# Attention scores as 32x64 tiles, and the values of four batches in one burst, in a fused adapter and attention kernel

## What was changed

Scores: the block-diagonal queries are gone. The transposed queries are copied by VectorE in one instruction, and each batch's scores are four matmuls on 32x64 tiles, one to a key head (32 rows of contraction, 64 columns for 2 heads x 32 tokens), into two PSUM banks, two column halves in each. The mask is two matmuls of 160 columns in place of one of 320. Values: the four batches of a group are multiplied in one burst in the group's batch k = 0, two groups later, with the new keys' values right behind. The output rows, the queries' transposes and the three transposes and sums of new probabilities stand in batch k = 2. The transposes of the group's own keys join a step and are copied by ScalarE. `x3` transposes go two tiles at a time, all copied by VectorE. The last two stores of keys become one, the square root for a pair of tiles stands ahead of the next copy on ScalarE, and ScalarE adds the diagonals of the two gathered tables ahead of the mask's preparation.

```diff
-K_PARTS = (slice(0, 2), slice(2, 4), slice(4, 6), slice(6, 7), slice(7, 8))
+K_PARTS = (slice(0, 2), slice(2, 4), slice(4, 6), slice(6, 8))
...
-        qbd = sb("qbd", [P, 2, HH * BT, G, T])
+        queries = sb("queries", [P, 2, BT, HH, T])
...
+        S_ps = [two.rearrange("p (q k) -> p q k", q=2)[:, :, 0:KEYS] for two in (two_banks[0][:, :], two_banks[1][:, :])]
+        step_ps = [bank[4], bank[5]]
+        PTn_ps = bank[6][:, 0:HH * P]
+        rsum_ps = bank[6][:, HH * P:2 * HH * P]
+        O_ps = bank[7][:, 0:BT * HH * T].rearrange("p (b n) -> p b n", b=BT)
+        qT_ps = bank[7][:, 0:HH * P].rearrange("p (h k) -> p h k", h=HH)
+        res_ps = bank[7][:, HH * P:HH * P + D]
...
+                if m % BT == 2 and m + 2 < B:
+                    first = (m + 2) % 8
+                    nc.scalar.copy(ring[:, first:first + BT, STEP_W:],
+                                   step_ps[m % 2][:, STEP_W:STEP_W + P].rearrange("p (b t) -> p b t", b=BT))
...
+            def queries_out(g):
 
                 dve.wait_ge(p_qT, g + 1)
                 if g >= 2:
                     dve.wait_ge(p_s, BT * (g - 1))
...
+                nc.vector.tensor_copy(queries[:, g % 2, :, :, :].rearrange("p j h t -> p h j t"),
+                                      qT_ps.rearrange("p h (j t) -> p h j t", j=BT)).then_inc(v_queries, 1)
...
-                nc.tensor.matmul(S_ps[n % 2], sel_sb[:, j, :], free(bad[:, g, :], (0, HH), (1, KEYS)), start=True, stop=False)
-                for h in range(HH):
-                    last = nc.tensor.matmul(S_ps[n % 2][:, h, :], qbd[:, g % 2, BT * h + j, :, :].rearrange("p g t -> p (g t)"),
-                                            ring[:, n % 8, HH * WINDOW:], start=False, stop=(h == HH - 1))
+                for q in range(2):
+                    nc.tensor.matmul(S_ps[n % 2][:, q, :], sel_sb[:, j, :], bad[:, g, :], start=True, stop=False)
+                for k in range(G):
+                    rows = slice(HD * k, HD * k + HD)
+                    half = slice(HH * T * (k % 2), HH * T * (k % 2) + HH * T)
+                    last = nc.tensor.matmul(S_ps[n % 2][half, k // 2, :], queries[rows, g % 2, j, :, :].rearrange("p h t -> p (h t)"),
+                                            ring[rows, n % 8, HH * WINDOW:], start=False, stop=True)
                 last.then_inc(p_s, 1)
...
+            def values(g):
+
+
+                pe.wait_ge(a_step, BT * g + 8)
+                if g >= 1:
+                    pe.wait_ge(v_res, g)
+                pe.wait_ge(v_queries, min(g + 3, TILES))
+                for j in range(BT):
+                    n = BT * g + j
+                    for k in range(G):
+                        cols = slice(HH * T * k, HH * T * k + HH * T)
+                        nc.tensor.matmul(O_ps[HD * k:HD * k + HD, j, :], hist[:, n, KW + HD * k:KW + HD * k + HD],
+                                         ring[:, (n + 4) % 8, cols], start=(j == 0), stop=False)
                 pe.wait_ge(a_ptn, g + 1)
                 pe.wait_ge(v_ptn, g + 1)
                 for k in range(G):
+                    last = nc.tensor.matmul(bank[7][HD * k:HD * k + HD, 0:BT * HH * T],
                                             qkv[:, g, QW + KW + HD * k:QW + KW + HD * k + HD],
+                                            PTbd[:, g % 2, k, :, :].rearrange("p b n -> p (b n)"), start=False, stop=True)
                 last.then_inc(p_o, 1)
...
+            for n in range(B):
                 g, k = divmod(n, BT)
+                scores(n)
                 if n == 0:
                     step_in(-1)
+                step_in(n)
+                if k == 0 and g >= 2:
+                    values(g - 2)
+                if k == 2:
+                    if g >= 2:
+                        rows_out(g - 2)
+                    if g + 1 < TILES:
+                        queries_in(g + 1)
+                    if g >= 1:
+                        new_probs_in(g - 1)
+                if n in (0, 2):
+                    x3_in(2 + n // 2)
+            step_in(B)
+            step_in(B + 1)
+            values(TILES - 2)
+            new_probs_in(TILES - 1)
             rows_out(TILES - 2)
+            values(TILES - 1)
             rows_out(TILES - 1)
```

More of the change, by code:

```diff
@@ L82 @@
                   ("adapter", 1), ("order", RUNS * B), ("in_block", 2 * BLOCK),
-                  ("ring", WINDOW), ("ends", ENDS), ("group", P), ("t_eye", T), ("behind", 1),
+                  ("ring", WINDOW), ("ends", ENDS), ("group", P // 2), ("ht_eye", HH * T), ("behind", 1),
                   ("q_scale", HD), ("k_scale", HD), ("scaling", 1)):
@@ L150, in sem @@
             return ctx.enter_context(nc.semaphore(name))
-        bank = [ctx.enter_context(nc.psum_tensor(f"bank{i}", [P, 512], F32)) for i in range(8)]
+        two_banks = [ctx.enter_context(nc.psum_tensor(f"banks{i}", [P, 1024], F32)) for i in range(4)]
+        bank = [two_banks[i // 2][:, 512 * (i % 2):512 * (i % 2) + 512] for i in range(8)]
         cst = sb("cst", [P, CONST_W])
@@ L306, in cond_resid_kernel @@
         C_ps = bank[2][:, 0:D]
-        z_ps = bank[3]
+        z_ps = bank[3][:, :]
         x1_ps = [[bank[i][:, 0:D] for i in two] for two in ((4, 5), (6, 7), (2, 3), (4, 5))]
@@ L310, in cond_resid_kernel @@
         x3T_ps = [bank[i][:, 0:D].rearrange("p (c n) -> p c n", c=C) for i in (3, 2)]
-        x3_ps = [bank[5][:, 0:D], bank[6][:, 0:D]]
+        x3_ps = [bank[i].rearrange("p (i c n) -> p i c n", i=2, c=C) for i in (6, 3, 6, 6)]
         kv_ps = [bank[i][:, 0:2 * KW] for i in (5, 6, 7)]
         q_ps = [bank[i][:, 0:QW] for i in (0, 1, 2)]
[L315 to L326, removed]
+        S_ps = [two.rearrange("p (q k) -> p q k", q=2)[:, :, 0:KEYS] for two in (two_banks[0][:, :], two_banks[1][:, :])]
[5 more added lines that the diff above has]
+        res_ps = bank[7][:, HH * P:HH * P + D]
         block = ctx.enter_context(nc.Block())
@@ L445, in _ @@
                 nc.scalar.activation(diagonal, diagonal, ACT.Identity, bias=1.0).then_inc(ready, 1)
+            act.wait_ge(v_shift, 1)
+            for i in range(TILES):
+                nc.scalar.activation(ends[:, i, :], cv("ends"), ACT.Identity, bias=shifted[:, i:i + 1]).then_inc(a_ahead, 1)
             act.wait_ge(p_C, 1)
@@ L451, in _ @@
             nc.scalar.activation(cossin[:, :, 1, :], ang[:], ACT.Sin).then_inc(a_sin, 1)
+            act.wait_ge(v_shift, 2)
+            for i in range(TILES):
+                nc.scalar.activation(bad[:, i, BLOCK:WINDOW], cv("ring")[:, BLOCK:], ACT.Relu, scale=-1.0,
+                                     bias=still_bad[:, i:i + 1]).then_inc(a_bad, 1)
             for k in range(PAIRS):
@@ L476, in _ @@
                     j = i - 1
+                    if j >= 2 and j % 2 == 0:
+                        k_root(j // 2 - 1)
                     act.wait_ge(p_kv, i)
@@ L492, in _ @@
                 nc.scalar.copy(qkv[:, j, 0:QW], q_ps[j % 3]).then_inc(a_qraw, 1)
+                if j == 0:
+                    k_root(3)
                 act.wait_ge(a_qraw, j + 1)
                 nc.scalar.activation(sq[:, j, :], qkv[:, j, 0:QW], ACT.Square).then_inc(a_qsq, 1)
-                if j == 0:
-                    k_root(4)
                 if j == 3:
@@ L518, in exps @@
                     nc.scalar.activation(Pr[:, n % 8, h, :], S_ps[n % 2][:, h, :], ACT.Exp, bias=negmax[:, n % 4, h:h + 1],
[L519 to L532, removed]
+                                         accum_out=esum[:, g % 2, BT * h + j:BT * h + j + 1]).then_inc(a_exp, 1)
             def new_probs_out(g):
@@ L538, in new_probs_out @@
                 if g >= 2:
-                    act.wait_ge(p_o, BT * (g - 1))
-                    act.wait_ge(v_o, g - 1)
+                    act.wait_ge(p_o, g - 1)
                 elif g == 0:
@@ L545, in new_probs_out @@
                     rows = slice(T * j, T * j + T)
-                    last = nc.scalar.copy(PTbd[rows, g % 2, :, j, :, :], PTn_by_head(rows))
+                    last = nc.scalar.copy(PTbd[rows, g % 2, :, j, :], PTn_ps[rows].rearrange("p (g n) -> p g n", g=G))
                 last.then_inc(a_ptn, 1)
             q_root(1)
-            qbd_out(0)
             q_root(2)
-            for i in range(X3_ON_ACT):
-                act.wait_ge(p_x3, i + 1)
-                nc.scalar.copy(x1[:, i, :], x3_ps[i % 2]).then_inc(a_x3, 1)
             step_out(-2)
@@ L558, in _ @@
             step_out(-1)
-            for n in range(B + 7):
+            for n in range(B + 3):
                 g, k = divmod(n, BT)
@@ L564, in _ @@
                     step_out(n)
-                if k == 2 and g + 1 < TILES:
-                    qbd_out(g + 1)
                 if k == 2 and 1 <= g <= TILES:
@@ L760, in _, with x3_out @@
             q_sums(2)
-            def qbd_out(g):
+            def x3_out(two):
+                dve.wait_ge(p_x3, two + 1)
+                nc.vector.tensor_copy(x1[:, 2 * two:2 * two + 2, :].rearrange("p i n -> p (i n)"),
```

(151 more changed lines are left out.)

62 lines of the change are left out of this document (19 added, 43 removed).

## The computation

```python
B, T, D, G, HH, HD, WINDOW = 32, 32, 256, 4, 2, 32, 128
x = x + L0(x); x = x + L1(x); x = x + L2(x)
q, k, v = x @ Wq.T, x @ Wk.T, x @ Wv.T          # 8, 4, 4 heads of 32
q, k = rope(rms(q), pos), rope(rms(k), pos)      # pos = kv_lens + t
k_blocks[blk, :, off] = k; v_blocks[blk, :, off] = v
k_all, v_all = k_blocks[block_tables], v_blocks[block_tables]
scores = einsum("bghtd,bgsd->bghts", q, k_all) * SCALE
allowed = (kpos <= pos) & (kpos > pos - WINDOW)
p = softmax(where(allowed, scores, -inf))
o = einsum("bghts,bgsd->bghtd", p, v_all)
out = x + o @ Wo.T
```

## Baseline

| | before |
|---|---|
| median of 3 executions | 120.14 us (119.83 to 121.18) |
| the profiled execution's own time | 119.78 us |
| its span in the trace | 117.8 us |
| TensorE (PE) busy | 106.8 us, 91%, 926 instructions |
| TensorE weight loads (PEld) | 79.4 us, 67% |
| VectorE (DVE) busy | 91.9 us, 78% |
| ScalarE (ACT) busy | 83.1 us, 71% |
| GpSimd (POOL) busy | 68.3 us, 58% |
| chain of waits that ended last | PE 51%, DMA 13%, ACT 11%, issue 11%, DVE 10% |

### Its profile

One profiled execution on the slowest core, in us unless ns is written; L12 is line 12 of the kernel. 1 busy time (PEld: TensorE's weight loads), 2 busy tenths in 40 slices (PEclk: granted clock), 3 DMA queues, 4 the chain that ended last, 5 costly groups with the idle time before them and its releaser, 6 DMA issues.

```text
span 117.8 us, 3188 instructions
## 1 busy us (share of the span) xinstructions
PE 106.8 (91%) x926; PEld 79.4 (67%) x926; DVE 91.9 (78%) x270; ACT 83.1 (71%) x295; POOL 68.3 (58%) x70
## 2 busy tenths in 40 slices
PE   6999999999999956668798999999999999999970
PEld 2453676789988824657676786887777878877550
DVE  5597999897789997598678798688997766865741
ACT  4008748567886998575898697896878987979510
POOL 8557677767763077777777777677777710000000
PEclk9999999999999999999999999999999999999999
DMA  3998669744587221321222122121313320000102
GB/s 81 419 361 232 248 179 222 229 130 125 147 245 228 77 77 26 93 64 46 77 55 68 38 68 72 33 68 44 100 38 81 89 60 0 24 29 0 45 0 89
DMA packets 11696, 12.69 MB, mean 108 GB/s; under 512 B 5777, under 2 KB 9530, under 8 KB 11552
## 3 DMA queue, kind: packets, MB, share of 16 engines
q1 hardware_dynamic: 8176, 5.58, 16.8%
q0 software_dynamic: 3072, 4.87, 15.1%
q10 hardware_dynamic: 432, 2.05, 4.4%
HBM read 13.65 MB, written 2.52 MB: 137 GB/s over the span
## 4 chain that ended last, share of the span: by engine, by line
PE 51%; DMA 13%; ACT 11%; issue 11%; DVE 10%; POOL 2%; SPq 0%; POOLq 0%; ACTq 0%; DVEq 0%
PE bank L1052 10%; PE bank L975 5%; PE bank L1108 5%; PE bank L1033 5%; PE bank L1050 4%; PE bank L1091 4%; DMA cst<-const 3%; PE bank L960 3%; PE bank L1076 3%; DMA w_rows<-early 3%; DMA hist<-new_rows,patch_idx 3%; PE bank L1068 3%; ACT early L518 3%; DMA early<-w_rows 2%; PE bank L1029 2%
## 5 line engine op out<-in xcount | busy, mean ns | idle before, releaser
L413 POOL DMA_INDIRECT hist<-new_rows,patch_idx x32 | 33.3, 1041 | 9.8 <-issue 9.2
L518 ACT ACTIVATE early<-bank,negmax 128x160 f32<-128x160 f32 x64 | 24.6, 390 | 10.8 <-DVE negmax L788 9.5
L399 POOL DMA_INDIRECT hist<-cache,hist_idx x22 | 21.6, 981 | 7.7 <-issue 6.4
L1052 PE MATMUL bank<-early,qbd 128*128 128x160 f32 x128 | 22.6, 299 | 0.0
L788 DVE TENSOR_REDUCE negmax<-bank 128x2 f32<-128x320 f32 x32 | 15.7, 489 | 8.1 <-PE bank L1052 6.9
L1052 PEld LDWEIGHTS bank<-early,qbd 128*128 128x128 f32 x128 | 19.4, 192 | 0.6
L508 ACT COPY early<-bank 128x384 f32<-128x384 f32 (+2 forms) x36 | 15.8, 442 | 0.8 <-issue 0.5
L518 ACT ACTIVATION_READ_ACCUMULATOR early<-bank,negmax 128x1 f32 x64 | 12.6, 197 | 0.0
L405 POOL DMA_INDIRECT qkv<-new_rows,patch_idx x8 | 8.4, 1050 | 7.0 <-DMA new_rows<-qkv 4.8
L1033 PE MATMUL bank<-cst,early 128*128 128x128 f32 x64 | 12.3, 274 | 0.0
L1029 PE MATMUL bank<-cst,hist 128*128 128x128 f32 x32 | 8.9, 279 | 2.9 <-DMA hist<-new_rows,patch_idx 2.8
(11 more groups left out here) (156 smaller groups left out, 218.4 us busy)
## 6 DMA issues: line engine op xcount, KB each, us to landing
hist<-cache SPq DMA_DIRECT2D x80, 16.0 KB
early<-xT ACTq DMA_DIRECT2D x1, 1024.0 KB, 7.0
out<-junk SPq DMA_DIRECT2D x8, 128.0 KB
new_rows<-qkv SPq DMA_DIRECT2D x3, 256.0 KB, 2.6
low_sb<-low SPq DMA_DIRECT2D x2, 320.0 KB, 4.4
Wqkv_sb<-WqkvT ACTq DMA_DIRECT2D x1, 512.0 KB, 4.9
hist<-new_rows,patch_idx POOLq DMA_INDIRECT x32, 2.5
cst<-const ACTq DMA_DIRECT2D x1, 468.0 KB, 3.9
```

The costliest lines, as they stand in the source:

```text
L399: nc.gpsimd.indirect_dma_start(hist[:, b, :], None, cache, bass.IndirectOffsetOnAxis(ap=hist_idx[:, b:b + 1].bitcast(U32), axis=0)).then_i ...
L413: nc.gpsimd.indirect_dma_start(hist[:, b, :], None, new_rows[0:rows], bass.IndirectOffsetOnAxis(ap=patch_idx[:, b:b + 1].bitcast(U32), axi ...
L518: nc.scalar.activation(Pr[:, n % 8, h, :], S_ps[n % 2][:, h, :], ACT.Exp, bias=negmax[:, n % 4, h:h + 1], accum_out=esum[:, g % 2, HH * j ...
L1052: last = nc.tensor.matmul(S_ps[n % 2][:, h, :], qbd[:, g % 2, BT * h + j, :, :].rearrange("p g t -> p (g t)"), ring[:, n % 8, HH * WINDOW: ...
```

## Timing with the edit

Change in run time: +2.6%.

The changed kernel takes 124.63 us (median of 4 executions, 123.23 to 125.16) against 120.51 us before on the same chip. The ratio is 1.0264, 95% interval 1.0135 to 1.0392: slower by 3.2 us, where 5.5 us less were forecast. The profiled execution took 124.13 us, with a span of 122.3 us.

A forecast was written before the change was run, and what follows sets the result against it. TensorE's stream was taken to bound the kernel from batch 4 on. Some 6 us saved in the loop and 1 at the start, less 1.5 given back, made 120.1 - 5.5 = 114.6 us, between 111.5 and 118.5.

The forecast's parts named there:

- a batch costs what TensorE's stream costs: Loop from batch 4 on: TensorE, busy 9.82 of 10 us, sets the cost of a batch, about 2 us.
- 6 saved: Loop: burst 0.7 and scores 0.2 us less per four batches, some 6 us over the 27 batches left.
- 1.5 given back: Loop: about 1.5 us lost again, since VectorE's rotations make some groups as long on VectorE as on TensorE.
- The burst: Values in the loop: four visits of 0.35 us become one of about 0.67, 0.7 less per four batches.
- The scores on 32x64 tiles: Scores in each batch: 0.55 us becomes about 0.50 with 0.24 of overhead, hardly a gain.
- the forecast's worst case: Scores: no tiles overlap, 0.55 us more per batch, 17 against 7 saved, about 130 us; slower in all 0.11.
- The start: Ahead of the loop: merged last key stores save VectorE steps, so the patch landing at 53.5 comes 1 us earlier.
- The tail: After the loop: keeps its length, the last two groups' values, scaling and output rows following one another through one bank.

## Review

### Why the prediction was wrong

**The main cause.** The change puts three jobs of TensorE, the output rows, the queries' transposes and the new probabilities with their sums, behind one another in the same batch of each group of four, 2.0 us between the scores of two batches. Taking the output rows alone out of that batch, with all else as changed, brought the time from 123.68 to 120.08 us (ratio to the kernel before from 1.0264 to 0.9965); putting the three jobs together in the kernel before with only the burst added (the values of four batches in one visit) took it from 116.85 to 121.18 us. These are 3.6 and 4.3 us, as much as the whole measured loss of 3.2 and more. In the profiles moving the output rows took 4.0 us off the loop from batch 4 to batch 31 (54.3 to 50.3), while the tail stayed as long (12.74 and 13.05). While TensorE works through this clump, VectorE and ScalarE have no scores to work on: in one group VectorE was idle for 1.15 and 1.08 us, with the output rows moved for 0.28 and 1.08. Then the delayed maximum, the copies of the new probabilities, the addition of the output rows and the next maximum stand in line on VectorE, and TensorE waits: 3.4 us of 40, in place of 0.9 in the kernel before and 0.4 with the output rows moved.

**The step that failed** is the forecast's first: "a batch costs what TensorE's stream costs". It was true of the kernel before, where TensorE was busy 9.82 of 10 us. The sum then took it as true of the new order and counted TensorE's time alone, without asking whether the other engines still had work while TensorE did its long jobs. For the loop the forecast was 4.5 us less (6 saved, 1.5 given back); in the profiles it came out 2.1 us longer from batch 4 to batch 31, and 2.0 shorter with the output rows moved. The diff showed the order, and the durations stood in the old trace, where the output rows of a group, in batch k = 3, took 0.97 us:

```profile
76.76 1.13 PE L1108 MATMUL bank<-Wo_sb,spare 128*128 128x256 f32 x4
77.73 0.30 PE L1050 MATMUL bank<-bad,sel_ints 128*128 128x320 bf16 x1
```

With 0.65 for the new probabilities and 0.22 for the queries' transposes in the same trace, a clump of some 1.8 us could have been estimated. The forecast looked at how much work each engine has, not at when its inputs come. The 1.5 us that it gave back, because the rotations of queries on VectorE make some groups as long there as on TensorE, was the right kind of thought, but about load and not about order.

**The burst** was forecast to save 0.7 us of TensorE's time in a group, and it does. With the burst alone, the values and new values of four batches take 1.11 us from the end of the transposes ahead of them to the mask (77.93 to 79.04); the kernel before spent four visits of 0.35 us and 0.43 for the new values, 1.83 us. Alone, the burst made the kernel 3.3 us faster (116.85 against 120.12 us, ratio 0.9708). That is less than 0.7 a group would make, 4.7 us over 27 batches: a group fell by 0.44 us, as other waits came up (TensorE idle 2.0 us of 40 in place of 0.9).

**The scores on 32x64 tiles** were forecast as hardly a gain, and they are none. The eight passes take 0.43 us in place of 0.55 for four full passes, and the first four, one to a tile, start within 0.02 us of one another. So tiles do overlap, and the forecast's worst case, about 130 us if they did not, fell away. But the way in and out costs as much: from the mask's start to the first pass it is 0.23 us in place of 0.14, though the mask's two matmuls start only 0.07 us apart, and the first transpose behind the passes takes 0.17 in place of 0.11. Together this is 0.83 against 0.80. Where another transpose stands first behind the passes (74.39), that one takes 0.16 and the next 0.11. The Trainium skill's page "TensorEngine Tiling (Array Packing)" says under "Key Properties" that changing the tiling mode drains TensorE; the 0.17 against 0.11 agrees.

**The start** of the loop was forecast 1 us earlier, because the last two stores of keys become one and the patch of the window behind them would land sooner. That patch was issued 0.3 us earlier (50.08 us against 50.38) and landed 0.7 earlier (52.85 against 53.52), and TensorE no longer waited for it, but batch 4 started 1.1 us later. TensorE lay nearly idle from 43 to 45 us (busy 0.33 us in each; 0.40 and 0.73 in the kernel before), the granted clock fell to 0.50 and stayed there to 55, and the passes ahead of batch 4 ran at that clock. Twenty spare transposes in the idle stretch held the clock at 1.0 and brought batch 4 to 53.85 us, 0.4 earlier than in the kernel before. But the time stayed at 124.40 us, with the loop behind it 0.7 us longer: TensorE waited for transfers of keys there, and the clump was still in place. So the half clock made batch 4 late, and no cost of it in the kernel's time could be measured here.

**The tail** was forecast to keep its length; it grew from 11.37 to 12.74 us. The values, scaling, output rows and addition of the last two groups follow one another through one bank, where the kernel before had banks of their own for values and for output rows, and TensorE is idle there four times, for 2.8 us. Of this 0.56 us is a wait for the bank (the second burst starts 0.11 us after the addition has ended); the rest are waits for ScalarE's ring copy, for the new probabilities and for the scaling. That is traced, not tested by a run. The tiles write the scores of a batch to two banks, so two batches hold four, and queries, values and output rows share one. The Trainium skill's page "PSUM — Partial Sum Buffer" says under "PSUM bank collisions raise a hardware error" that PSUM is to be guarded by semaphores per bank and quadrant of partitions, or more simply per bank, and not per address. The Trainium skill says there too that two writes from different row tiles into one bank and quadrant raise the error. The code keeps to both (scores that share a bank go to separate halves of its partitions, and the burst waits for an addition that reads other columns of its bank); no run here shows what happens without.

**What stays open.** With the output rows moved, the changed kernel is level with the kernel before, and not 5.5 us faster: in the profiles its loop is 2.0 us shorter, but its batch 4 starts 0.8 us later and its tail is 1.7 us longer. It is 3.2 us above the burst alone. In the traces 1.7 us of this lie in the tail (13.05 against 11.35) and 1.3 in the loop; no run separates the tiles from the shared bank.

### What to carry to other kernels

When one engine is saturated and the others run at 80% behind it, a saving on it counts only while its order feeds the others evenly: spread long jobs that the next batch does not need over the batches. Here moving one of three such jobs out from between two batches' scores was worth 3.6 us. Before summing durations, lay out one period with all engines and see whether each has its input through the longest run of other work. When a wait is removed and turns up elsewhere, it may be the end of a longer chain; look for what started the chain. Here an earlier addition on VectorE removed the 0.67 us ahead of the burst, but 0.92 us then stood ahead of a later batch's scores, and the time stayed at 123.87 us.

### What the runs showed of the hardware that was not expected

The granted clock of TensorE fell from full (2.4 GHz) to half (1.2 GHz) after a stretch in which it was busy 0.66 of 2 us. It was at half from 45 to 55 us, in which TensorE was busy 9.23 of 10 us, and full again from there. With the idle stretch filled it stayed full. Passes on four 32x64 tiles start within 0.02 us of one another, but the way in and out cost some 0.15 us a visit (an estimate: 0.09 ahead of the first pass, 0.06 behind the last). A wait that the profile puts down to ScalarE's copy, ahead of the burst, was VectorE's addition: it went when only VectorE's order was changed.
